# Two-layer transformer block: the accumulation banks of the attention stage divided anew between row maxima and scores

## What was changed

Banks 0 to 2 now serve the maxima in turn, and banks 3 and 4 the scores. A maxima unit therefore waits for the reduction three units back instead of two, and a score unit for the exponential two units back instead of three. In the last twenty units, the ones without maxima, the scores go round the banks 3, 0, 1, 2 and 4; the first uses of 0, 1 and 2 wait until all maxima have been reduced, and from the fifth on a score unit waits for the exponential five units back. The selection of the first keys and queries at the start uses banks 3, 4, 5 and 7 instead of 2 to 5.

```diff
-SC_BANKS = 3
+MAX_BANKS, SC_BANKS = 3, 2
...
+def max_bank(b, kv, u):
+    return (UNITS * (KVH * b + kv) + u) % MAX_BANKS
...
+def last_units(b, kv, u):
+
+    return UNITS * (kv - 2) + u if b == B - 1 and kv >= 2 else None
...
+def score_bank(b, kv, u):
+
+    n = last_units(b, kv, u)
+    if n is not None and n % 5:
+        return (None, 0, 1, 2, 4)[n % 5]
+    return MAX_BANKS + (UNITS * (KVH * b + kv) + u) % SC_BANKS if n is None else MAX_BANKS
...
+def score_units_back(b, kv, u):
+
+    n = last_units(b, kv, u)
+    if n is None or n == 0:
         return SC_BANKS
-    return at + around - max(v for v in range(around) if v % SC_BANKS == at % SC_BANKS)
+    return None if n < 4 else 5
...
-        MAXB, SCB, AVB, PREB, POSTB = bank[0:2], bank[2:5], bank[5], bank[6], bank[7]
+        MAXB, SCB, AVB, PREB, POSTB = bank[0:3], bank[3:5], bank[5], bank[6], bank[7]
+        SELB = bank[3:6] + bank[7:8]
...
-                a.activation(w_ring[u][:], SCB[score_bank(par, kv, u)][:], ACT.Exp).then_inc(s["exp_done"], 1)
+                a.activation(w_ring[u][:], bank[score_bank(b, kv, u)][:], ACT.Exp).then_inc(s["exp_done"], 1)
...
-                most, filled = rowmax[kv % 2], MAXB[r]
+                most, filled = rowmax[kv % 2], MAXB[max_bank(b, kv, u)]
...
-                if not isinstance(k, int) or k >= 2:
-                    pe.wait_ge(s["max_done"], k - 1)
-
...
+                if k >= MAX_BANKS:
+                    pe.wait_ge(s["max_done"], k - MAX_BANKS + 1)
+
...
-                back = score_units_back(par, kv, u)
-                if not (isinstance(b, int) and b == 0 and UNITS * kv + u < SC_BANKS):
+                back = score_units_back(b, kv, u)
+                if back is None:
+                    pe.wait_ge(s["max_done"], KVH * UNITS * B)
+                elif b > 0 or UNITS * kv + u >= SC_BANKS:
                     pe.wait_ge(s["exp_done"], UNITS * g + u - back + 1)
```

More of the change, by code:

```diff
@@ L851, in first_rows @@
                     if i != 1:
-                        a.copy(q8[0][:, 2 * kv + i // 2], bank[2 + item % 4][:]).then_inc(s["first_rows"], 1)
+                        a.copy(q8[0][:, 2 * kv + i // 2], SELB[item % 4][:]).then_inc(s["first_rows"], 1)
                     elif kv > 0:
@@ L856, in first_rows @@
                             part = slice(HALF * r, HALF * r + SHIFT_ROW)
-                            a.copy(k8[0][part, kv], bank[2 + item % 4][part, :]).then_inc(s["first_rows"], 1)
+                            a.copy(k8[0][part, kv], SELB[item % 4][part, :]).then_inc(s["first_rows"], 1)
             for n, (name, b) in enumerate(HEAD):
@@ L1289, in _ @@
                         part = slice(HALF * r, HALF * r + SHIFT_ROW)
-                        v.tensor_copy(k8[0][part, 0], bank[3][part, :]).then_inc(s["first_keys"], 1)
+                        v.tensor_copy(k8[0][part, 0], SELB[1][part, :]).then_inc(s["first_keys"], 1)
                 for u in HEAD_MAX.get((name, b), ()):
@@ L1684, in max_waits, with max_piece, max_mask @@
                     pe.wait_ge(s[f"parts_loaded{par}"], 4 * 16 * stores(b))
-                if not isinstance(k, int) or k >= 2:
-                    pe.wait_ge(s["max_done"], k - 1)
-            def max_piece(par, kv, u, i):
+                if k >= MAX_BANKS:
+                    pe.wait_ge(s["max_done"], k - MAX_BANKS + 1)
+            def max_piece(b, par, kv, u, i):
                 r, pieces = MAX_UNITS[u]
                 qtile, j, at, n = pieces[i]
-                o = MAXB[r]
+                o = MAXB[max_bank(b, kv, u)]
                 mm(o[:, at:at + n], q8[par][HALF * r:HALF * r + SHIFT_ROW, 2 * kv + j, P * qtile:P * qtile + P],
                    k8[par][HALF * r:HALF * r + SHIFT_ROW, kv, 0:n], i == 0, False)
-            def max_mask(u, part):
+            def max_mask(b, kv, u, part):
                 r, pieces = MAX_UNITS[u]
-                half, o = slice(HALF * r, HALF * r + HALF), diagonal(MAXB[r], [at + n - P for _, _, at, n in pieces])
+                half, o = slice(HALF * r, HALF * r + HALF), diagonal(MAXB[max_bank(b, kv, u)], [at + n - P for _, _, at, n in pieces])
                 if part == 0:
@@ L1708, in score_waits, with score_piece, score_mask @@
                     pe.wait_ge(s[f"shift_loaded{kv % 2}"], 32 * (2 * b + kv // 2) + 32)
-                back = score_units_back(par, kv, u)
-                if not (isinstance(b, int) and b == 0 and UNITS * kv + u < SC_BANKS):
+                back = score_units_back(b, kv, u)
+                if back is None:
+                    pe.wait_ge(s["max_done"], KVH * UNITS * B)
+                elif b > 0 or UNITS * kv + u >= SC_BANKS:
                     pe.wait_ge(s["exp_done"], UNITS * g + u - back + 1)
-            def score_piece(par, kv, u, i):
+            def score_piece(b, par, kv, u, i):
                 r, pieces = SCORE_UNITS[u]
                 ktile, j, at, n = pieces[i]
-                o = SCB[score_bank(par, kv, u)]
+                o = bank[score_bank(b, kv, u)]
                 rows = slice(HALF * r, HALF * r + SHIFT_ROW + 2)
                 mm(o[:, at:at + n], k8[par][rows, kv, P * ktile:P * ktile + P], q8[par][rows, 2 * kv + j, P * ktile:T], i == 0, False)
-            def score_mask(par, kv, u, part):
+            def score_mask(b, kv, u, part):
                 r, pieces = SCORE_UNITS[u]
-                half, o = slice(HALF * r, HALF * r + HALF), diagonal(SCB[score_bank(par, kv, u)], [at for _, _, at, _ in pieces])
+                half, o = slice(HALF * r, HALF * r + HALF), diagonal(bank[score_bank(b, kv, u)], [at for _, _, at, _ in pieces])
                 if part == 0:
@@ L1731, in max_unit @@
                 for i in range(len(MAX_UNITS[u][1])):
-                    max_piece(par, kv, u, i)
+                    max_piece(b, par, kv, u, i)
                 for part in two:
-                    max_mask(u, part)
+                    max_mask(b, kv, u, part)
             def score_unit(b, par, past, kv, u):
@@ L1738, in score_unit @@
                 for i in range(len(SCORE_UNITS[u][1])):
-                    score_piece(par, kv, u, i)
+                    score_piece(b, par, kv, u, i)
                 for part in two:
-                    score_mask(par, kv, u, part)
+                    score_mask(b, kv, u, part)
             def both_units(b, par, past, kv, u, mb, mpar, mpast, mkv):
@@ L1747, in both_units @@
                 for i in range(len(SCORE_UNITS[u][1])):
-                    max_piece(mpar, mkv, u, i)
-                    score_piece(par, kv, u, i)
+                    max_piece(mb, mpar, mkv, u, i)
+                    score_piece(b, par, kv, u, i)
                 for part in two:
-                    max_mask(u, part)
-                    score_mask(par, kv, u, part)
+                    max_mask(mb, mkv, u, part)
+                    score_mask(b, kv, u, part)
             def av(b, par, kv, ktile):
@@ L1782, in select @@
                         pe.wait_ge(s["first_rows"], rows_copied(item - 4))
-                    o = bank[2 + item % 4][:]
+                    o = SELB[item % 4][:]
                     if i == 1:
```

## The computation

```python
x = x + _L0_attn_ref(_layernorm(x), ...)      # splat attention
x = x + _L0_ffn_ref(_layernorm(x), ...)       # quantized product
x = x + _L1_attn_ref(_layernorm(x), ...)      # causal attention: the stage of the change
x = x + _L1_ffn_ref(_layernorm(x), ...)       # 16 experts, top 1, and a shared expert

# in _L1_attn_ref
scores = jnp.einsum('bqhd,bkhd->bhqk', q, k) * scale
scores = jnp.where(causal[None, None], -jnp.inf, scores)
w = jax.nn.softmax(scores, axis=-1)
out = jnp.einsum('bhqk,bkhd->bqhd', w, v).reshape(b, s, E)
```

## Where the time went without the edit

| | before |
|---|---|
| measured time, median of 3 | 698.25 us (695.6 to 700.57) |
| profiled execution, its own time | 692.86 us |
| span of the profile | 691.1 us |
| TensorE (PE) busy | 578.0 us, 84% |
| VectorE (DVE) busy | 452.1 us, 65% |
| ScalarE (ACT) busy | 346.1 us, 50% |
| GpSimd (POOL) busy | 241.0 us, 35% |
| exponentials (line 844), x320 | 183.9 us busy, 597 ns each |
| row maxima (lines 1161, 1163, 1166), x320 | 84.6 + 43.5 + 85.5 us busy |

### Its profile

How to read it: one execution, slowest core, us unless ns; L and a number is a source line. 1 busy time by engine, 2 the same in 40 slices (tenths; PEclk the granted TensorE clock), 3 DMA queues, 4 the chain that set the end, 5 groups by cost and what they waited for, 6 DMA issues and landing times. The chain is left out here.

```text
span 691.1 us, 14570 instructions
## 1 busy us (share of the span) xinstructions
PE 578.0 (84%) x5023; PEld 324.5 (47%) x5028; DVE 452.1 (65%) x1310; ACT 346.1 (50%) x759; POOL 241.0 (35%) x299
## 2 busy tenths in 40 slices
PE   1889878988899889889889889889878874799994
PEld 1456543343454544544544544544544442466662
DVE  6286833578878868868868868868855232355552
ACT  4334823445665665665655665665645510244441
POOL 6554225112204324324324324324321312155553
PEclk9997989658999999999999999999989989799998
DMA  6700000014042052060060052042000507233330
GB/s 176 273 9 0 1 1 0 1 47 82 3 104 26 2 133 28 2 152 9 2 147 13 2 128 32 3 128 32 2 32 3 145 8 153 77 97 109 91 103 11
DMA packets 36553, 40.91 MB, mean 59 GB/s; under 512 B 5900, under 2 KB 29801, under 8 KB 36482
## 3 DMA queue, kind: packets, MB, share of 16 engines
q1 hardware_dynamic: 32434, 32.74, 19.7%
q0 software_dynamic: 3040, 6.32, 2.9%
q10 hardware_dynamic: 1008, 0.92, 0.6%
HBM read 24.27 MB, written 16.41 MB: 59 GB/s over the span
## 5 line engine op out<-in xcount | busy, mean ns | idle before, releaser
L844 ACT ACTIVATE stage<-bank 128x512 f32<-128x512 f32 x320 | 183.9, 597 | 127.9 <-PE bank L1445 118.1
L1445 PE MATMUL bank<-k,q 48*128 48x128 bf16 (+3 forms) x512 | 128.8, 318 | 28.6 <-DVE blocks L1166 15.5
L1445 PE MATMUL bank<-q,k 50*128 50x384 bf16 (+3 forms) x512 | 124.1, 310 | 0.6 <-ACT stage L844 0.6
L1166 DVE TENSOR_REDUCE blocks<-bank 128x4 f32<-128x512 f32 x128 | 85.5, 685 | 35.3 <-PE bank L1445 27.9
L1161 DVE TENSOR_REDUCE rowmax<-bank 128x1 f32<-128x512 f32 x128 | 84.6, 684 | 29.6 <-PE bank L1445 25.4
L1767 PE MATMUL bank<-stage,vv 128*32 128x512 f32 (+3 forms) x1024 | 90.5, 450 | 0.0
L1445 PEld LDWEIGHTS bank<-k,q 48*128 48x128 bf16 x512 | 35.5, 96 | 107.6 <-DVE blocks L1166 41.3
L1445 PE MATMUL bank<-causal,pick 64*128 64x128 bf16 (+1 forms) x320 | 76.0, 238 | 0.0
L1445 PE MATMUL bank<-causal,identb 64*128 64x256 bf16 (+2 forms) x320 | 75.9, 238 | 0.0
L1445 PE MATMUL bank<-causal_t,pick 64*128 64x128 bf16 (+1 forms) x320 | 73.7, 232 | 0.0
L1445 PE MATMUL bank<-causal_t,identb 64*128 64x256 bf16 (+2 forms) x320 | 73.4, 232 | 0.0
(11 more groups left out here) (261 smaller groups left out, 1198.6 us busy)
## 6 DMA issues: line engine op xcount, KB each, us to landing
stage<-expert_rows SPq DMA_DIRECT2D x47, 128.5 KB
q<-q_parts SPq DMA_DIRECT2D x14, 384.0 KB, 6.4
gate_up<-in_gate_up SPq DMA_DIRECT2D x1, 4096.0 KB, 13.6
q_parts<-qt SPq DMA_DIRECT2D x7, 384.0 KB
k<-k_parts SPq DMA_DIRECT2D x14, 192.0 KB, 7.0
xres<-in_x SPq DMA_DIRECT2D x8, 256.0 KB, 4.3
q_parts<-qt SPq DMA_DIRECT2D x7, 256.0 KB
expert_rows<-pad_rows SPq DMA_DIRECT2D x10, 128.5 KB
```

The costliest lines, as they stand in the source:

```text
L844: a.activation(w_ring[u][:], SCB[score_bank(par, kv, u)][:], ACT.Exp).then_inc(s["exp_done"], 1)
L1166: v.tensor_reduce(four, filled[:].rearrange("p (n c) -> p n c", n=TILES), AX, ALU.max).then_inc(s["max_done"], 1)
L1445: mm = lambda o, l, r, start=True, stop=True: t.matmul(o, l, r, start=start, stop=stop)
```

## Expected

The prediction took TensorE to carry the stage of maxima and scores, with its bank waits on the path. Its sum was 698 - 18 + 11 = about 691 us, with a range of 681 to 704 us.

## Measured

The edit saved 2.1% of the run time.

The changed kernel took 683.02 us (median of 10 runs, 674.38 to 696.8) against 697.09 us for the kernel before (10 runs, 690.89 to 703.22): ratio 0.9785, 95% interval 0.9736 to 0.9834. In a second measurement it took 685.07 us against 694.52 us: 0.9881, interval 0.985 to 0.9911. So it is faster, by 1.2 to 2.2%. Ratios leave disturbed executions out and medians do not, so the two need not agree. The two profiled executions took 692.86 us before and 685.4 us after, so the traces show 7.5 us of the gain.

What follows compares the result with a forecast made beforehand.

Steps and rivals of the forecast that it cites:

- The 7 us: Forecast gain in the stage of maxima and scores: 18 us of waits gone, 11 us of new ones, 698 to about 691 us.
- the sum: Whole kernel: 698 - 18 + 11 = about 691 us, from waits for maxima banks and score banks.
- Some 18 of 26 us of waits for maxima: At the maxima: a third bank lets VectorE be some 0.7 us late, so about 18 of 26 us go.
- 10 to 12 us of new ones: At the scores: with two banks the exponential must end within one unit of TensorE, adding 10 to 12 us of waits.
- The reason given for the price: At the scores: other work and ScalarE's waits for GpSimd, up to 1.8 us each, are no longer hidden by three banks.
- The step that failed: Maxima and scores: TensorE carries this stage, so its waits, 26.2 us and 0.8 us, lie on the path.
- the engine that carries the stage: Maxima and scores: TensorE was taken to carry the stage, putting its bank waits on the path.
- The last twenty units were to gain nothing from five banks: End of the attention: scores hardly waited there, 0.8 us in all, so five banks gain nothing.

## Review

### Why the prediction was right in its range and wrong in its place

**The main cause.** The time came from the first twenty maxima units, which run before there is any score. With the third bank given to these alone the kernel took 685.15 us against 692.55 us (ratio 0.9883, interval 0.9812 to 0.9953); with all of the change except that, the ratio was 0.9985 (0.9935 to 1.0035). From the first reduction to the first exponential the kernel before needed 24.8 us, the changed one 16.5 us; everything else together took 666.3 us before and 667.1 us after. The new banks of the first selection are not the cause: the run without the third bank at the start had them too, and its stretch took 24.6 us.

**How the bank does it.** With two banks TensorE stood still for 0.79 us after the second maxima unit, until a reduction had ended:

```profile
123.22 0.39 PE L1445 MATMUL bank<-k,q 48*128 48x512 bf16 x1 [0.79 <-DVE rowmax L1161]
```

At 124.7 us its granted clock fell to the lower level (1.2 GHz, half of 2.4 GHz) and stayed there for the remaining 22.5 us of the stretch and 8.2 us beyond; the mean of the stretch was 0.55. With three banks TensorE first stood still after the third unit, for 0.48 us:

```profile
123.53 0.39 PE L1458 MATMUL bank<-k,q 48*128 48x512 bf16 x1 [0.48 <-DVE rowmax L1174]
```

It stood still three times more, for 0.44, 0.77 and 0.48 us, the longest of them for VectorE's work on the maxima and not for a bank, and the clock fell only at 135.2 us; the mean was 0.88. The Trainium skill, page "TensorE: Matmul & The Clock Gate", section "A second HAM failure mode: psum-queue depth-cycling", says that short idle times of TensorE between groups of matmuls, as it goes round its accumulation banks, can make the clock swing between its two levels. This trace agrees in that the clock fell after such idle times, with 22.5 us of the stretch at the lower level for two banks and 4.1 us for three; inside the stretch it fell once and did not come back.

Two effects add up. At the low clock the products are longer: a selection of queries took 622 ns before and 380 ns at full clock. And the reductions wait: 0.86 us from one to the next with two banks, 0.60 us with three, both at the low clock. That the clock matters without a third bank was shown on the kernel before with its two banks: a product of constants behind each of the twenty units kept the clock at 1.00, and the stretch took 20.6 us, 4.2 of the 8.3 us, although these products took 7.8 us of TensorE. What the bank would save at full clock is open: with the products in place three banks also took 20.6 us, TensorE being busy for 20.3 of them.

**The size: inside the range, by luck.** The prediction was 691 us, 7 us less than before, in a range from 681 to 704 us. The measured medians were 683.02 against 697.09 us, 14.1 us less, and 685.07 against 694.52 us, 9.5 us less; the traces differ by 7.5 us. The 7 us were to come from the long stage of maxima and scores. That stage gave next to nothing, and the start, which the sum left out, gave 8.3 us.

**About right: the exchange of waits.** Some 18 of 26 us of waits for maxima were to go, and 10 to 12 us of new ones to come up at the scores. The whole span shows 26.2 falling to 10.8 us, 15.4 less, and 0.8 rising to 9.1 us, 8.3 more. The reason given for the price also holds: ScalarE is held up by GpSimd. Its timeline after, in a key group (ten units) at full clock:

```profile
437.28 0.72 ACT L805 CAST parts<-rot 128x320 bf16<-128x320 f32 x1 [1.76 <-POOL rot L642]
437.82 0.29 ACT L828 COPY shift_t<-bank 32x128 bf16<-32x128 bf16 x1
438.01 1.05 ACT L857 ACTIVATE stage<-bank 128x512 f32<-128x512 f32 x2
```

ScalarE waited 1.76 us for GpSimd and did two other things before it came to its two exponentials, and TensorE stood still for 1.20 us until 438.74 us, for the first of them:

```profile
438.74 0.21 PE L1458 MATMUL bank<-k,q 48*128 48x128 bf16 x1 [1.20 <-ACT stage L857]
```

This wait of 1.20 us comes once in each of the first seven sequences, 8.4 of the 9.1 us; in the six middle ones it follows the same 1.76 us for GpSimd. With three score banks the same wait of ScalarE had stopped no score unit.

**Wrong: that fewer waits there would be less time there.** The step that failed is the one that took waits of TensorE, spread over the attention, for time on the path. The 7 us were to come from there, but with all of the change except the third bank at the start the ratio was 0.9985. In the six middle sequences the waits for maxima fell from 15.9 to 4.4 us, 11.5 less, but 7.2 us came up at the scores, 2.8 us at a transpose whose rows GpSimd prepares, and 0.3 us at the transpose of the maxima (4.1 us before, 4.4 us after). That leaves 11.5 - 7.2 - 2.8 - 0.3 = 1.2 us, and the six sequences became 2.8 us shorter, while the first sequence became 2.6 us and the first half of the last one 2.2 us longer. The sum had no term for the two transposes. Stretches of single key groups at full clock, second, third and fourth of one sequence, before:

```profile
412.50:426.40 13.90, 12.27 (x132) 6.47 (x128) 11.89 (x40) 7.12 (x14) 7.40 (x7) 1.00 0.47 60
426.40:438.20 11.80, 11.53 (x130) 5.84 (x131) 10.10 (x25) 7.48 (x15) 1.04 (x1) 1.00 0.01 3
438.20:450.20 12.00, 10.30 (x128) 6.16 (x125) 10.38 (x26) 7.97 (x16) 5.54 (x8) 1.00 0.01 2
```

and the same after:

```profile
405.60:419.20 13.60, 12.09 (x130) 6.56 (x126) 11.91 (x40) 7.06 (x14) 7.41 (x7) 1.00 0.52 67
419.20:431.00 11.80, 11.53 (x128) 5.85 (x129) 10.09 (x25) 7.51 (x15) 1.04 (x1) 1.00 0.01 3
431.00:442.60 11.60, 10.09 (x127) 6.25 (x124) 9.92 (x25) 7.85 (x15) 5.53 (x8) 1.00 0.01 2
```

Only 0.3, 0.0 and 0.4 us are saved. The first busy time behind the length is TensorE's and the third VectorE's: 11.89, 10.10 and 10.38 us before, 86% of these groups. The prediction called TensorE the engine that carries the stage; here VectorE is busy nearly as long. It has to reduce every maxima unit and does the other work of the stage besides; a bank lets it be late, but takes none of its work away. That this load is why so little is saved was not tried.

**Wrong: nothing said of the start.** The 24.8 us ahead of the first score, which became 8.3 us shorter, were not in the sum at all. TensorE's waits for VectorE in it are only 2.6 us, so a list of waits doesn't point there; the granted clock of 0.55 does.

**Nearly right: the end.** The last twenty units were to gain nothing from five banks. They took 15.6 us, against 16.5 us with three before, and 17.8 us when the two banks were kept to the end.

**Left open.** With three banks for maxima and two for scores the first sequence is 2.6 to 3.7 us longer in all four traces that have them (47.3 to 48.3 us against 44.6 and 44.7 us), with 18.6 to 21.0 us at the low clock against 15.0 and 15.8 us. That takes back about what the six middle sequences gain (2.8 us). Which wait brings the clock down there was not tried.

### What to carry to other kernels

Look at the granted clock by stretches before adding up waits: here a stretch of 24.8 us, most of it at half clock, gave 8.3 us, and the long stage, with most of the waits, next to nothing. A wait that goes away can come back at the next product in line, so count what TensorE will wait for then. Where nothing else competes for a bank, here before the first score, it can be given for that stretch alone. To see whether a stall or the clock costs the time, put harmless products into the stalls, and check that they don't make TensorE the limit.

### What the runs showed that was not expected

Twenty useless products, 7.8 us of TensorE, made the stretch 4.2 us shorter and the kernel faster (ratio 0.9834, interval 0.9727 to 0.9941). With them the clock didn't fall once in the stretch, with two banks or with three; without them it fell in every trace, 1.7 to 2.2 us after the first reduction had begun with two banks (124.7 and 122.7 us), and 10.8 to 12.5 us after with three. At the low clock three banks kept VectorE's reductions 0.60 us apart, so TensorE at half speed was still fast enough for them; with two banks at the same clock they were 0.86 us apart.
